# Two transposes moved from TensorE to DMAs, and the second layer's weight conversions moved to another stage

**Profile.** One profiled execution on the slowest core, in us unless ns is written; L12 is line 12 of the kernel. 1 busy time (PEld: TensorE's weight loads), 2 busy tenths in 40 slices (PEclk: granted clock), 3 DMA queues, 4 the chain that ended last, 5 costly groups with the idle time before them and its releaser, 6 DMA issues.

```text
span 2569.0 us, 44213 instructions; the slowest of 8 cores (2540.9 to 2569.0 us)
## 1 busy us (share of the span) xinstructions
PE 2125.6 (83%) x14024; PEld 1106.0 (43%) x14024; DVE 1287.0 (50%) x2328; ACT 904.2 (35%) x1868; POOL 374.4 (15%) x433
## 2 busy tenths in 40 slices
PE   2248668366799996999988988899999998989988
PEld 1123323133454453554544544344455454545544
DVE  4357756345445454554554543544555545465531
ACT  2233323223425433344342532342334334243420
POOL 0021224100002111010110110101202011020202
PEclk9669888775799998999999989899999999999999
DMA  6869999823357485463637545245254352624333
GB/s 160 183 167 140 135 146 182 137 87 70 98 165 159 119 201 115 143 171 101 195 103 193 147 114 173 71 179 179 95 160 138 98 184 91 209 90 155 125 123 116
DMA packets 125141, 360.91 MB, mean 140 GB/s; under 512 B 20598, under 2 KB 40694, under 8 KB 122680
## 3 DMA queue, kind: packets, MB, share of 16 engines
q1 hardware_dynamic: 100728, 239.47, 30.7%
q0 software_dynamic: 24192, 118.61, 24.3%
HBM read 342.20 MB, written 96.31 MB: 171 GB/s over the span
## 4 chain that ended last, share of the span: by engine, by line
PE 63%; DMA 15%; DVE 8%; issue 5%; ACT 4%; DVEq 2%; SPq 1%; POOL 0%; ACTq 0%; POOLq 0%
PE pg L1251 27%; PE pg L1264 10%; PE pa L1128 5%; DMA x2r<-xs 4%; PE pa L1162 3%; PE pa L1174 3%; DMA wqkvb<-xs 3%; PE pt L1186 3%; PE pa L1219 3%; DMA x_sp<-x2r 3%; PE pa L1177 2%; DMA xT_sp<-xfT 2%; DVE xin L1628 2%; DVE ng L1589 1%; DVEq L1438 1%
## 5 line engine op out<-in xcount | busy, mean ns | idle before, releaser
L1251 PE MATMUL pg<-hT,w1r 128*128 128x384 bf16 (+1 forms) x4224 | 714.3, 328 | 9.3 <-DMA w1r<-w1b_sp 9.0
L1251 PEld LDWEIGHTS pg<-hT,w1r 128*128 128x128 bf16 x4224 | 409.8, 98 | 292.3 <-issue 29.4
L1264 PE MATMUL pg<-w2s,ms 128*128 128x512 bf16 (+1 forms) x1672 | 453.9, 382 | 5.7 <-DVE ms L1670 5.7
L1374 ACT ACTIVATE pr<-pa,ng 128x640 bf16<-128x640 f32 (+4 forms) x304 | 229.3, 754 | 421.0 <-DVE ng L1589 377.8
L1670 DVE SCALAR_TENSOR_TENSOR ms<-pg,b1b,gl 128x384 bf16<-128x384 f32 (+1 forms) x264 | 163.3, 619 | 425.1 <-PE pg L1251 425.1
L1589 DVE TENSOR_REDUCE ng<-pa 128x1 f32<-128x640 f32 (+4 forms) x304 | 234.9, 773 | 174.9 <-PE pa L1177 172.0
L1404 ACT ACTIVATE gl<-pg,b1b 128x384 bf16<-128x384 f32 (+1 forms) x264 | 153.3, 581 | 478.1 <-PE pg L1251 478.0
L1186 PE MATMUL pt<-identb,pr 128*128 128x128 bf16 (+1 forms) x1408 | 133.2, 225 | 80.1 <-DVE pT L1598 47.0
L987 POOL TENSOR_TENSOR rs<-rs,b2b 128x512 f32<-128x512 f32 (+1 forms) x76 | 96.6, 1272 | 536.0 <-DMA rs<-mid_sp 535.1
L1264 PEld LDWEIGHTS pg<-w2s,ms 128*128 128x128 bf16 (+1 forms) x1672 | 132.2, 98 | 80.3 <-issue 13.1
L1186 PEld LDWEIGHTS pt<-identb,pr 128*128 128x128 bf16 (+1 forms) x1408 | 97.4, 100 | 157.3 <-issue 127.6
(11 more groups left out here) (153 smaller groups left out, 2435.2 us busy)
## 6 DMA issues: line engine op xcount, KB each, us to landing
w1r<-w1b_sp SPq DMA_DIRECT2D x264, 512.0 KB, 4.3
w1b_sp<-w POOLq DMA_DIRECT2D x14, 1536.0 KB, 20.7
mid_sp<-xin POOLq DMA_DIRECT2D x72, 256.0 KB, 2.6
rs<-mid_sp SPq DMA_DIRECT2D x72, 256.0 KB
wqkvb<-xs SPq DMA_DIRECT2D x32, 512.0 KB, 6.6
x2r<-xs SPq DMA_DIRECT2D x22, 512.0 KB, 17.6
xTb<-xT_sp SPq DMA_DIRECT2D x26, 384.0 KB, 6.0
x_sp<-x2r POOLq DMA_DIRECT2D x18, 512.0 KB, 17.8
```

The lines of the kernel that those rows point to most:

```text
L1251: mm = t.matmul(pg[:, 512 * q:512 * q + w], w1r[n % RW1][:, 1024 * q + 128 * c:1024 * q + 128 * c + 128], hT[:, 388 * c + c0:388 * c + c0 ...
L1264: mm = t.matmul(pg[0:X.m, 512 * hf:512 * hf + 512], ms[:, 388 * j + q0:388 * j + q0 + X.m], w2s[:, DIM * j + 512 * hf:DIM * j + 512 * hf + ...
L1374: sc.activation(out=pr[n % 3][0:m, 0:w], in_=ps[0:m, 0:w], func=AF.Exp, bias=ng[0:m, n % 4:n % 4 + 1], accum_out=ng[0:m, z:z + 1]).then_in ...
```

**Timings so far.**

| | us |
|---|---|
| median of 3 runs | 2627.95 |
| lowest, highest | 2573.71, 2820.91 |
| the profiled execution's own time | 2571.11 |
| its span, slowest core | 2569.0 |
| TensorE busy | 2125.6 (83%) |
| VectorE busy | 1287.0 (50%) |
| ScalarE busy | 904.2 (35%) |
| GpSimd busy | 374.4 (15%) |

**Task.**

```python
def _layer(x, wqkv, qs, ksc, wo, lg, lb, w1, b1, w2, b2):
    h = shift_token(x)
    q, k, v = jnp.split(h @ wqkv, 3, axis=-1)      # 8 heads of 64
    q, k = rotary_xpos(l2norm(q) * qs, l2norm(k) * ksc)
    o = local_attention(q, k, v)                   # window 512, looks one window back
    x = x + o @ wo
    h = layernorm(shift_token(x)) * lg + lb
    a, g = jnp.split(h @ w1 + b1, 2, axis=-1)      # width 2 x 2730
    return x + (a * gelu(g)) @ w2 + b2

x = x + _L0_attn_ref(_layernorm(x), ...)           # 4 x 4096 x 1024
x = x + _L0_ffn_ref(_layernorm(x), ...)            # two _layer calls
```

**Patch.** The probabilities are transposed by a DMA on the sync queue (D) from `pr`, of which there are now 2 buffers and not 3, into `pT`, now 4 and not 2. The product with the values comes 4 slots behind the scores, not 3. The first layer's result is transposed by a DMA from `x1b` to `x1t`. The conversions of the second layer's weights go one row block at a time into the a parts, at 8 of the 22 steps. `nx`, `ny`, `na` and `nb` share the memory of `prs`; parts of buffers that the 4-row tile leaves unwritten are cleared.

```diff
+LAG = 4
+CONV_AT = (2, 5, 7, 10, 12, 15, 17, 20)
@@ a_part
+        if f < NG and j in CONV_AT:
+            q = len(CONV_AT) * f + CONV_AT.index(j)
+            if q < 2 * NJ:
+                out.append(("w1c" if q < NJ else "w2c", dict(l=1, i=q % NJ, j0=n)))
@@ b_part
-    slots = len(units) + 3 if units else 2 * (hi - lo)
+    slots = len(units) + LAG if units else 2 * (hi - lo)
-        if 0 <= f < NG and k in (2, 10, 18) and 3 * f + k // 8 < 16:
-            q = 3 * f + k // 8
-            at = dict(l=1, j0=HEADS * units[k][0] + units[k][1])
-            out.append(("w1c", dict(i=q, **at)) if q < 8 else ("w2c", dict(i=q - 8, **at)))
-        if 0 <= k - 2 < len(units):
-            out.append(("T", dict(i=units[k - 2][0], h=units[k - 2][1])))
-            out.append(("C", dict(i=units[k - 2][0], h=units[k - 2][1])))
         if k < len(units):
             out.append(("S", dict(i=units[k][0], h=units[k][1])))
+            out.append(("D", dict(i=units[k][0], h=units[k][1])))
...
-        if 0 <= k - 3 < len(units):
-            out.append(("A", dict(i=units[k - 3][0], h=units[k - 3][1])))
+        if 0 <= k - LAG < len(units):
+            out.append(("A", dict(i=units[k - LAG][0], h=units[k - LAG][1])))
@@ buffers
-        nx, ny = (sbt(nm, [48, GW], F32) for nm in ("nx", "ny"))
-        prs = sbt("pr", [128, 1920], BF16)
-        pr = [prs[:, 640 * i:640 * i + 640] for i in range(3)]
-        na, nb = (prs.bitcast(F32)[0:48, GW * i:GW * i + GW] for i in range(2))
-        pT = [sbt(f"pT{i}", [128, 640], BF16) for i in range(2)]
+        prs = sbt("pr", [128, 3840], BF16)
+        pr = [prs[:, 640 * i:640 * i + 640] for i in range(2)]
+        pT = [prs[:, 640 * i + 1280:640 * i + 1920] for i in range(LAG)]
+        na, nb, nx, ny = (prs.bitcast(F32)[0:48, GW * i:GW * i + GW] for i in range(4))
@@ sync engine
+                elif k == "D":
+                    X, S = TILES[i], BY["S", n].a
+                    w, r = 128 * X.nk, max(X.m, 16)
+                    sy.wait_ge(free_a[S % 2], S // 2 + 1)
+                    if n >= LAG:
+                        which, no = av_done(n - LAG)
+                        sy.wait_ge(full_v if which else s_av, no)
+                    sy.dma_start_transpose(out=pT[n % LAG][:, 0:w].rearrange("p (j q) -> p j q", q=128)[:, :, 0:r],
+                                           in_=pr[n % 2][0:r, 0:w]).then_inc(s_pT[n % LAG], 16)
+                elif k == "xt":
+                    f, at, hf = W2N[i]
+                    r = max(TILES[at].m, 16)
+                    sy.wait_ge(s_xc, i + 1)
+                    if i >= 2:
+                        sy.wait_ge(s_x1s[i % 2], 16 * (i // 2))
+                    sy.dma_start_transpose(out=x1t[i % 2].rearrange("p (c u) -> p c u", c=4)[:, :, 0:r],
+                                           in_=x1b[i % 2][0:r, :]).then_inc(s_x1d[i % 2], 16)
@@ gpsimd
-                    if l == 1:
-                        S = BY["S", s.j0].a
-                        gp.wait_ge(full_a[S % 2], S // 2 + 1)
-                    gp.dma_start(out=w1b_d[l][j0:j1], in_=w1_d[l][j0:j1]).then_inc(s_w1c[i] if l == 0 else s_w1c1, 16)
+                elif k == "w1c":
+                    gp.wait_ge(full_b[1], BY["w1", s.j0].b1 + 1)
+                    gp.dma_start(out=w1b_d[1][i], in_=w1_d[1][i]).then_inc(s_w1c1, 16)
@@ TensorE
-                elif k == "T":
...
-                    for j in range(X.nk):
-                        mm = t.transpose(ptb[:, 128 * j:128 * j + X.m], pr[n % 3][0:X.m, 128 * j:128 * j + 128],
-                                         ident[0:X.m, 0:X.m])
-                    mm.then_inc(full_t, 1)
                 elif k == "A":
-                    t.wait_ge(free_t, BY["T", n].t + 1)
+                    t.wait_ge(s_pT[n % LAG], 16 * (n // LAG + 1))
-                elif k == "xt":
...
-                    for c in range(4):
-                        mm = t.transpose(pb[:, 128 * c:128 * c + m], x1b[i % 2][0:m, 128 * c:128 * c + 128],
-                                         ident[0:m, 0:m])
@@ ScalarE
-                    if n >= 3:
-                        sc.wait_ge(full_t, BY["T", n - 3].t + 1)
+                    if n >= 2:
+                        sc.wait_ge(s_pT[(n - 2) % LAG], 16 * ((n - 2) // LAG + 1))
-                    sc.activation(out=pr[n % 3][0:m, 0:w], in_=ps[0:m, 0:w], func=AF.Exp,
+                    sc.activation(out=pr[n % 2][0:m, 0:w], in_=ps[0:m, 0:w], func=AF.Exp,
-                elif k == "C" and n % 2 == 0:
...
-                    sc.copy(out=pick(pT[0]), in_=pick(ptb)).then_inc(free_t, 1)
-                elif k == "xt":
...
-                    sc.copy(out=pick(x1t[i % 2]), in_=pick(pab[s.a % 2])).then_inc(free_a[s.a % 2], 1)
@@ VectorE
-                elif k == "C" and n % 2 == 1:
...
-                    v.tensor_copy(out=pick(pT[1]), in_=pick(ptb)).then_inc(free_t, 1)
```

More of the change, by code:

```diff
@@ L146, in put @@
                  "kr": ("t", "v") if s.n == QK0[s.g] else ("v",), "vp": ("a",), "S": ("a",),
-                 "T": ("t",), "A": ("v",) if s.h == 0 else (), "oq": ("t",), "wo": ("a",), "l2": ("a",), "w1": ("b0", "b1"),
-                 "w2": ("b0",) if s.h == 0 else ("b1",), "xt": ("a",), "wx": ("a",)}.get(kind, ())
+                 "A": ("v",) if s.h == 0 else (), "oq": ("t",), "wo": ("a",), "l2": ("a",), "w1": ("b0", "b1"),
+                 "w2": ("b0",) if s.h == 0 else ("b1",), "wx": ("a",)}.get(kind, ())
         if kind == "A" and s.h > 0:
@@ L331, in b_part @@
             later.setdefault(min(k + 1, slots - 1), []).append(("xt", dict(i=n)))
-        if 0 <= k - 3 < len(units):
-            out.append(("A", dict(i=units[k - 3][0], h=units[k - 3][1])))
+        if 0 <= k - LAG < len(units):
+            out.append(("A", dict(i=units[k - LAG][0], h=units[k - LAG][1])))
         ffn(goal)
-        if 0 <= k - 3 < len(units):
-            at, h = units[k - 3]
+        if 0 <= k - LAG < len(units):
+            at, h = units[k - LAG]
             if h == HEADS - 1:
@@ L723, in build_program @@
         s_rst = [sem(f"rs_out{i}") for i in range(4)]
+        s_pT = [sem(f"pT_in{i}") for i in range(LAG)]
+        s_x1d = [sem(f"x1T_in{i}") for i in range(2)]
         s_x1s = [sem(f"x1T_out{i}") for i in range(2)]
@@ L814, in sync_program @@
                     else:
-                        sy.wait_ge(s_w1c1, 128)
+                        sy.wait_ge(s_w1c1, 16 * NJ)
                     sy.dma_start(out=w1r[i % RW1], in_=w1b_d[l][j]).then_inc(s_w1[i % RW1], 16)
@@ L868, in sync_program @@
                     sy.wait_ge(full_b[1], BY["w2", W2N0[NG] - 1].b1 + 1)
-                    sy.wait_ge(s_w2c, 128)
+                    sy.wait_ge(s_w2c, 16 * NJ)
                     for c in range(2):
@@ L939, in gpsimd_program @@
                                      in_=w2_d[l][:, 11 * c:11 * c + 11, :]).then_inc(s_w2, 16)
+                elif k == "w1c" and l == 0:
+                    j0, j1 = 3 * i, min(3 * i + 3, NJ)
+                    gp.dma_start(out=w1b_d[0][j0:j1], in_=w1_d[0][j0:j1]).then_inc(s_w1c[i], 16)
                 elif k == "w1c":
-                    j0, j1 = 3 * i, min(3 * i + 3, NJ)
-                    if l == 1:
-                        S = BY["S", s.j0].a
-                        gp.wait_ge(full_a[S % 2], S // 2 + 1)
-                    gp.dma_start(out=w1b_d[l][j0:j1], in_=w1_d[l][j0:j1]).then_inc(s_w1c[i] if l == 0 else s_w1c1, 16)
-                elif k == "w2c":
[L947 to L951, removed]
+                    gp.wait_ge(full_b[1], BY["w1", s.j0].b1 + 1)
+                    gp.dma_start(out=w1b_d[1][i], in_=w1_d[1][i]).then_inc(s_w1c1, 16)
+                elif k == "w2c":
+                    gp.wait_ge(full_b[1], BY["w1", s.j0].b1 + 1)
+                    gp.dma_start(out=w2b_d[:, i, :], in_=w2_d[1][:, i, :]).then_inc(s_w2c, 16)
                 elif k == "ora":
@@ L1006, in gpsimd_program @@
                     X = TILES[at]
-                    gp.wait_ge(free_a[s.a % 2], s.a // 2 + 1)
+                    gp.wait_ge(s_x1d[i % 2], 16 * (i // 2 + 1))
                     gp.dma_start(out=xT_d[1][4 * hf:4 * hf + 4, :, 1 + X.q0:1 + X.q0 + X.m].rearrange("c p u -> p c u"),
@@ L1197, in tensor_program @@
                         v0 = 512 * vslot(X.k0 + 128 * j) + 64 * h
-                        mm = t.matmul(pv[0:X.m, 64 * h:64 * h + 64], pT[n % 2][:, 128 * j:128 * j + X.m],
+                        mm = t.matmul(pv[0:X.m, 64 * h:64 * h + 64], pT[n % LAG][:, 128 * j:128 * j + X.m],
                                       vr[:, v0:v0 + 64], start=(j == 0), stop=(j == X.nk - 1))
@@ L1268, in tensor_program @@
                         mm.then_inc(full_b[hf], 1)
-                elif k == "xt":
[L1270 to L1274, removed]
-                    for c in range(4):
-                        mm = t.transpose(pb[:, 128 * c:128 * c + m], x1b[i % 2][0:m, 128 * c:128 * c + 128],
-                                         ident[0:m, 0:m])
-                    mm.then_inc(full_a[s.a % 2], 1)
```

(11 more changed lines are left out.)

**Forecast.** Outside the first third of the span TensorE was taken to bound the kernel. The sum was 2571 + 108 (slower attention loop) - 10 (lighter DMA load) = about 2670 us, range 2400 to 2900; slower by over 2% had 0.52.

**Outcome.** Change in run time: +6.5%.

The changed kernel takes 2744.6 us (median; 2722.21 to 2875.54) against 2600.83 us of the kernel before in the same comparison: a ratio of 1.065, interval 1.051 to 1.079, slower. The profiled execution has a span of 2736.6 us on its slowest core. Runs in which one die is disturbed are left out of the ratio, so it is not the quotient of the medians: it compares 2738.12, 2751.07 and 2722.21 us with 2573.71 and 2565.24.

What follows compares the result with a forecast made beforehand.

Steps and rivals of the forecast that it cites:

- Two units take the landing time plus an exponential, so 2.75 us each: Attention units: exponential n waits for transpose n-2; landing 4.5 us, exponential 0.79, handing over 0.2, so 5.5 per two.
- The forecast's 108 us: Loss in stretches of 24 attention units: 78 us against 69.5, or 8.5 x 12.7 = 108 us.
- The conversions give 10 us back: In the b parts, which the conversions leave, the lighter DMA load was to give 10 us back, as an estimate.
- The queue's order costs a few us a stretch at most: In-order sync queue: loads that wait for a store to land hold transposes back, a few us a stretch at most.
- hoped-for 225 us: TensorE's transposes and waits before them, 17.7 us per 24 units: up to 225 us saved if DMA transposes cost nothing.

Runs made afterwards that it cites:

- deep buffers and late loads: Changed kernel with four probability buffers, six transposed, six slots' distance, and residual loads later in the sync queue: 2558.80 us, ratio 0.9942 to the kernel before.

**Why the prediction was right, and where its steps missed.**

The prediction was 2670 us, 2400 to 2900, with slower the likeliest; the changed kernel took 2744.6 us, 6.5% more than before (ratio 1.065). Direction and range held. Several of the steps did not.

**The main cause.** Two buffers of probabilities are too few for the time that a transposed tile takes to land. An exponential must wait until the transpose of the unit two back has landed; ScalarE waited 330 us for this, and TensorE 155 us for ScalarE. The runs show it by changing the buffers and little else. With a third buffer of probabilities alone the ratio to the kernel before fell from 1.065 to 1.027; with four, and six of transposed ones and a distance of six slots ("deep buffers" below), to 1.003. The transfers were the same in all three. The traces show where: the b stretches of layer 2 (from the last gelu of an a part to the first of the next) took 95 us each with two buffers, 86 with three, 83 with four, and 86 before the change (sums of 476.2, 430.8, 413.8 and 430.6 us over five), and ScalarE's waits for transposes fell from 330 to 178 and 145 us. What the conversions cost in their new place, below, is in all of these kernels.

**"Two units take the landing time plus an exponential, so 2.75 us each": right mechanism, wrong shape.** The forecast had one landing time for all, 4.5 us. The median is 2.8 us from the issue, and 3.3 us from the end of the exponential, as the loop counts it. With the exponential's 0.9 us, two units then take 4.2 us, 2.1 each, which is the pace that they keep anyhow: the usual transpose costs nothing, but leaves the loop no slack. What makes the kernel slower is the tail: 105 of 304 transposes landed over 4 us after their exponential, the worst 35.7 us, and the mean is 4.3. Of these 105, 56 took over 4 us from their own issue; most of the others were issued over 1 us late. The forecast's 108 us for all 304 units stands beside 104 measured on the slowest core (83 in the b stretches, 21 in the first attention) and 121 on the median one. That it came so close is partly luck: it put down an even pace of 2.75 us, where the trace has units 2.1 us apart and stops of 2 to 5 us between some of them.

**The double price of a stall was missing.** The forecast counted time in which TensorE stands, and no slower clock. In the four microseconds in which TensorE started again after a stop of 3.8 us the granted clock was 0.50, the 1.2 GHz level, and in three of layer 2's b stretches it was 0.88 on average where the kernel before had 1.00. TensorE had 120 matmuls fewer per stretch and was still busy 76.0 us, as before with 75.7. With deep buffers and late loads it was at 0.99 and busy 68.8 us: only then the removed transposes show.

**"The conversions give 10 us back": the sign was wrong.** The step was that attention would profit from the lighter DMA load; for the first products, to which the conversions went, it had no cost at all. Moved alone in the kernel before, the conversions cost 1.3%, or 34 us (ratio 1.011 to 1.015): the a parts of layer 1 (the first products, from first to last gelu) grew by 59 us on the slowest core and 48 on the median one, the waits for weights went from 9.0 to 48.0 us, and the b stretches on the median core gave nothing back (568.7 us against 569.4). In the changed kernel these a parts grew by 63 us, and with the 10 us that were to come back this is the size of the some 70 us by which it was slower than forecast. A stretch whose DMA engines are busy at 0.67 and whose weights arrive through 5 buffers is not free. But the move is the better place for this kernel: with the conversions back beside the DMA transposes the ratio was 1.100, not 1.065. The same traffic costs 64 us in the a parts and would cost 147 in the b stretches (56 and 127 on the median cores), where it delays transposes that a two-buffer loop waits for: ScalarE's waits for them rose from 330 to 480 us. That run also had the conversions in larger pieces, and the share of this was not measured.

**"The queue's order costs a few us a stretch at most": right.** With the loads that wait for a store put later, the b stretches gained 28 us on the median core, 2 to 3 us each; the ratio, 1.057, can't be told from 1.065. With deep buffers it is 0.994 against 1.003, 20 us. The queue counts in a second way as well: a transpose issued behind 1.2 MB of loads for the next block landed after 6.9 us. How much of the slow landings is this and how much is traffic from the other queue was not taken apart.

**The first attention was priced like any other 32 units.** From its first exponential to the first gelu it took 130.4 us on the median core, against 104.8 before and 104.6 with the conversions moved alone. One transpose took 30.2 us to issue and 34.6 us to land there, while the first layer's w2 was loaded and converted. A third buffer brought the stage to 120.1 us and deep buffers to 119.1; a single wait of 29.3 us stayed.

**Where did the hoped-for 225 us go?** In the best case that was the price of the transposes on TensorE. In the kernel with deep buffers and late loads the b stretches are 98 us shorter than before on the slowest core (914.6 against 1012.4), and 84 on the median one. Of the 98 the a parts with conversions take 55 us and the stretch up to the first gelu 12, and 30 us are left in the profiled execution, 0.6% of the time by the ratio. One part of the missing half shows in the trace. The 225 us counted 17.7 us per 24 units, 5.2 of them waits of TensorE before the transposes. In three stretches of layer 2 TensorE's busy time fell by 6.9 us each (75.7 to 68.8), but its idle time did not fall (8.6 and 9.4): it waits for something else instead. For what is open: in the whole execution ScalarE waits 315 us for VectorE's maxima (378 before the change), which fits the chain of scores, maximum and exponential, but no run changed that chain.

On the transfer itself the Trainium skill says, in "Advanced Engine Details and Errata", section "X-Bar Transpose (TRN2)", that transpose DMAs are as fast as regular ones. The trace does not bear this out per byte, and what was measured decides: a transpose of 128x640 (160 KB) took 2.9 us to land in the median and a plain store of 256 KB 3.2, and while a transpose held the DMA engines it moved half as much in the same time as the plain loads and stores, as the last section shows. The Trainium skill's "DMA: Bandwidth & Descriptors", section "Rules for kernel authors", advises to issue a DMA early and to wait on its semaphore late. The changed kernel waits late for the product (four slots) but two slots later for the buffer it reads from, and the runs put the loss at that second wait.

**What to carry to other kernels.**

When work moves from an engine to a DMA, size the buffers on both sides of the transfer, source as well as destination, by its slow landings and not by its median one; here going from two source buffers to four (and from four destinations to six) was worth 6%, and the whole change then stood level with the kernel before. Count a stall of TensorE of several us twice, once for standing and once for the slower clock behind it. Traffic that nobody waits for still has to be placed: price it by what it delays in that stage, and by how many buffers stand between.

**What the runs showed of the hardware.**

- A DMA transpose from SBUF to SBUF took the sync engine 1.1 to 1.2 us to issue and 2.2 us at the least to land, nearly whatever its size: 16x128 landed in 2.2 us at the least and 2.3 in the median; 128x640, forty times as much, in 2.6 and 2.9, with 1.09 and 1.20 us to issue.
- It moves in small pieces. Packets under 512 bytes rose from 20,598 to 228,854, 208,000 for the 342 transposes, and the hardware queue's bytes by 50 MB. The DMA share of a b stretch in layer 2 went from 0.30 to between 0.69 and 0.76 for the same loads and stores, once the transposes kept pace.
- These pieces occupy the DMA engines longer per byte. In the changed kernel's b stretch from 2061.9 to 2156.0 us the packets of at most 256 bytes moved 3.9 MB in 367 us of engine time, added over the 16 engines (10.7 KB per us and engine), and those of 2 KB and more 7.4 MB in 361 us (20.6 KB). With deep buffers and late loads the small ones moved 8.0 to 9.3 KB per us and engine.
- An issue can hold the issuing engine. While the load of w2 with its conversion was under way on the other queue, a single transpose held the sync engine for 30.2 us, and one did so for 28.1 to 32.0 us on each of the eight cores.
